# Layer norm statistics: one aggregate per 128-token tile in place of six small instructions per sequence

## The chip, the cores and the metric

The kernel runs on one core of one Trainium2 chip. The metric is the device time of one execution in microseconds; the time before is the median of three runs, 1145.09 us (1144.57 to 1146.99). TensorE is called PE in the profile, VectorE DVE, ScalarE ACT, GpSimd POOL, SyncE SP.

## The reference, cut to what matters

Eight sequences of 512 token numbers pass through three stages, with residual additions around the second and third. Every vector has 128 features. The three stages:

- **Token stage**: an embedding gathered from a table, a position code, one softmax attention over the sequence, a layer norm, a feed-forward layer with GELU, a second layer norm with the same gain and bias.
- **Tower**: four layers, each a layer norm, a causal linear attention with 8 heads over buckets of 64 tokens, a second layer norm, and a feed-forward layer.
- **Gated experts**: a layer norm, 8 logits per token, the two largest of them, and 8 feed-forward experts, all computed for both weights.

The operation that the change is about stands in all three:

```
def layer_norm(z, g, b):
    mu = jnp.mean(z, axis=-1, keepdims=True)
    var = jnp.mean((z - mu) ** 2, axis=-1, keepdims=True)
    return (z - mu) * jax.lax.rsqrt(var + EPS) * g + b
```

## The kernel before

Tokens lie on the 128 partitions. A sequence is four tiles of 128 tokens by 128 features (`T = 4`), and sequences are handled in pairs: in every helper `s` is 0 or 1, the half of the pair, with its own buffers and semaphores. There are four pairs, and most stages are loops over pairs on each engine. The order of work on an engine is written out by hand, and engines are tied by semaphores that count up (`wait_ge`, `then_inc`). On one engine too, an instruction that reads what the one before it wrote waits on a semaphore: `Steps.done` increments a counter and waits for it.

**A layer norm's statistics** are taken by `stats` on DVE (from L614). It issues four `bn_stats` (L618), one per tile; each writes six numbers per token: count, mean and sum of squared deviations of the even and of the odd features. Then six instructions on 128x4 values, four tiles at once, join the two halves: `st_sum` (L622), `st_dif` (L623), `st_m2` (L624), a wait, `st_nmean` (L627, the mean negated), `st_dd` (L628), a wait, `st_var` (L630), which signals `stats_ready`. With a `count`, a wait on `next_rstd` stands before `st_nmean`, so that the numbers of the norm before are not overwritten while GpSimd reads them. `carry_wait` (L612) is a memset of one column that takes a wait ahead of the first `bn_stats`.

**GpSimd** then runs `pool_rstd` (L316 to L321): `st_ve` = variance + epsilon, a wait, the power -0.5 (about 1 us), a wait, `nb` = negated mean times that. VectorE or ScalarE normalise with these two numbers per token (L635, L1081).

`stats` is called 80 times: 8 after the token attention (`attn_stats`, inside the next pair's `token_attention`), 16 in the token feed-forward (`tok_sum` and `tok_out_stats`), 32 behind the tower's attention (`attn_residual`, then `x_stats`) and 24 behind its feed-forward (`ff_residual`). The eight norms ahead of the experts go another way: DVE issues only the `bn_stats` (`gate_stats`, L821 to L826), and GpSimd does the joining in twelve small instructions (`gate_norm`, L533 to L543; two large ones follow).

**Orders that matter here.** In the tower's attention loop DVE runs, for each pair: `attended(0)` of the pair before, `queries(0)`, `queries(1)`, `attended(1)`, then for each half `attn_residual`, `masked`, `x_stats`. So the second half's statistics stand directly ahead of the next `attended(0)`, which ends in `nrm` (L877) that PE's transposes wait for. In the same loop GpSimd runs for each half first `contexts` (six additions, `cm`, L458), then `back_rstd`. At the end of a layer's attention GpSimd goes on to split weights for the experts (L358, L361). In the token feed-forward DVE runs `tok_sum` of both halves, `tok_gain` of both (L635, L641), `split_input` of the next pair (L647, L649), whose `x_lo` starts PE's next matmuls, `tok_out_stats` of both, `tok_out` of both. In the experts DVE runs two 128x512 operations per unit (L998, L1017), and the `gate_stats` of the next sequence behind unit 2; PE issues three fp32r matmuls per unit and the down projection L1552 or a split one.

## Time and profile before

| what | value |
| --- | --- |
| median of three runs | 1145.09 us (1144.57 to 1146.99) |
| profiled execution, its own time | 1147.19 us |
| span of the profile of it | 1145.4 us |
| PE busy | 1051.7 us (92%), 5408 instructions |
| DVE busy | 871.3 us (76%), 2428 instructions |
| ACT busy | 722.7 us (63%), 1280 instructions |
| POOL busy | 657.4 us (57%), 961 instructions |
| chain that ended last | PE 66%, DVE 15%, issue 9%, POOL 6%, ACT 2% |

Busy shares are means over stages that are limited by different engines. The chain is followed back from the last instruction, at each step to what released it or to the instruction before it on its engine. In a timeline each row is a start, a duration, the engine, the line and the operation with what it writes and reads; "x3" joins three instructions into one row, and a bracket at the end gives idle time before the row and what ended it. DVE and ACT pipeline neighbouring instructions, so a row's end can lie behind the start of the next.

### The profile page before, as it was taken

Reading aid. Unit: us, or ns where it says so; the run is one execution under the profiler, and the core shown is the slowest. Engines: PE = TensorE matmul, PEld = TensorE weight load, DVE = VectorE, ACT = ScalarE, POOL = GpSimd, SP = SyncE. Lnnn points to the kernel's source line nnn. Section 1 sums busy time; section 2 is a strip of 40 time slices with the busy share of each in tenths; the row PEclk is TensorE's granted clock in tenths of the full one; section 3 lists DMA queues with packets and bytes.
Section 4 is the critical chain, followed back from the end, with each engine's and each line's share of the span. In section 5 each row is a group of like instructions: output and inputs, shape, how many; then the busy total and the mean of one; then the engine's idle time right before and its main releaser. Section 6 shows DMA issues by size and latency. Waiting matters only on the chain.

```text
span 1145.4 us, 19566 instructions
## 1 busy us (share of the span) xinstructions
PE 1051.7 (92%) x5408; PEld 751.3 (66%) x5408; DVE 871.3 (76%) x2428; ACT 722.7 (63%) x1280; POOL 657.4 (57%) x961
## 2 busy tenths in 40 slices
PE   5998888698998899898998989899999999999998
PEld 3766655576667766776667756576767666676765
DVE  2777888888766886588757773488888888888886
ACT  2333555465565545655565645588888788888886
POOL 7633367775318642475318641477776767677755
PEclk9999999799999999999999999999999999999999
DMA  5100000000000010000000000000000000000000
GB/s 169 36 0 0 0 1 19 1 0 12 26 19 1 0 38 0 20 0 12 25 19 1 0 1 0 1 1 10 1 9 0 9 0 9 6 3 9 0 10 9
DMA packets 9329, 13.74 MB, mean 12 GB/s; under 512 B 1344, under 2 KB 6848, under 8 KB 9152
## 3 DMA queue, kind: packets, MB, share of 16 engines
q1 hardware_dynamic: 8256, 11.08, 3.2%
q0 software_dynamic: 1024, 2.10, 0.7%
q8 instruction: 19, 0.31, 0.1%
q14 instruction: 30, 0.25, 0.1%
HBM read 11.08 MB, written 2.10 MB: 12 GB/s over the span
## 4 chain that ended last, share of the span: by engine, by line
PE 66%; DVE 15%; issue 9%; POOL 6%; ACT 2%; DVEq 0%; DMA 0%; POOLq 0%; ACTq 0%
PE ps L1552 12%; PE ps L1335 7%; PE ps L263 5%; PE ps L1515 5%; PE ps L1516 5%; PE ps L1517 5%; PE ps L1426 3%; PE ps L1385 2%; PE ps L1305 2%; PE ps L1306 2%; PE ps L1307 2%; PE ps L1531 2%; PE ps L1530 2%; PE ps L1532 2%; DVE st L618 2%
## 5 line engine op out<-in xcount | busy, mean ns | idle before, releaser
L1222 ACT ACTIVATE ps<-ps,c_moe 128x512 f32<-128x512 f32 x256 | 169.1, 661 | 61.5 <-DVE hT L998 59.9
L998 DVE TENSOR_TENSOR hT<-ps,rb 128x512 f32<-128x512 f32 x256 | 175.3, 685 | 38.2 <-PE ps L1517 32.6
L1223 ACT ACTIVATE pr<-hT,c_moe 128x512 f32<-128x512 f32 x256 | 182.8, 714 | 0.0
L1335 PE MATMUL ps<-g,w_f 128*128 128x512 f32 x320 | 164.3, 595 | 0.0
L1515 PE MATMUL ps<-x_hi,w_up_hi 128*128 (+1 forms) x256 | 157.8, 616 | 1.6 <-issue 1.6
L1107 ACT ACTIVATE g<-ps,w_f 128x512 f32<-128x512 f32 x160 | 108.2, 689 | 61.6 <-PE ps L1307 61.3
L319 POOL TENSOR_TENSOR st_ve<-st_var,eps_t 128x4 f32<-128x4 f32 x80 | 16.7, 209 | 196.8 <-DVE st_var L630 196.8
L458 POOL TENSOR_TENSOR cm<-cm 128x136 f32<-128x136 f32 x192 | 91.0, 474 | 64.9 <-DVE cm L863 51.4
L1305 PE MATMUL ps<-x_hi,w_hi 128*128 128x512 f32 x160 | 101.7, 636 | 12.6 <-DVE x_lo L649 12.6
L1516 PE MATMUL ps<-x_lo,w_up_hi 128*128 (+1 forms) x256 | 100.7, 393 | 0.0
L1517 PE MATMUL ps<-x_hi,w_up_lo 128*128 (+1 forms) x256 | 100.7, 393 | 0.0
L1017 DVE TENSOR_TENSOR kT<-ps,pr 128x512 f32<-128x512 f32 x128 | 87.8, 686 | 8.8 <-ACT pr L1223 6.9
L1017 DVE TENSOR_TENSOR qT<-ps,pr 128x512 f32<-128x512 f32 x128 | 87.7, 685 | 8.8 <-ACT pr L1223 7.2
L568 POOL TENSOR_TENSOR hid_hi<-kT,one_t 128x512 fp32r<-128x512 f32 x56 | 58.3, 1041 | 62.4 <-DVE kT L1017 62.4
L815 DVE TENSOR_TENSOR x<-ps,x 128x512 f32 (+1 forms) x64 | 44.0, 688 | 62.8 <-PE ps L263 51.1
L1552 PE MATMUL ps<-qT,w_down 128*128 128x512 f32 x176 | 90.0, 593 | 0.1
L1552 PE MATMUL ps<-kT,w_down 128*128 128x512 f32 x144 | 74.3, 597 | 1.9 <-ACT yT L1216 1.0
L571 POOL TENSOR_TENSOR hid_lo<-kT,hid_hi 128x512 fp32r<-128x512 f32 x56 | 73.0, 1304 | 4.4
L1515 PEld LDWEIGHTS ps<-x_hi,w_up_hi 128*128 128x128 f32 x256 | 48.4, 189 | 38.9 <-issue 34.5
L1065 ACT ACTIVATE hT<-ps,w_f 128x512 f32<-128x512 f32 x40 | 31.0, 778 | 66.2 <-PE ps L263 66.1
L263 PEld LDWEIGHTS ps<-con,n 128*128 128x128 f32 x352 | 43.0, 145 | 45.4 <-issue 41.3
L1516 PEld LDWEIGHTS ps<-x_lo,w_up_hi 128*128 128x128 f32 x256 | 48.4, 189 | 36.5 <-issue 32.6
(164 smaller groups left out, 2619.7 us busy)
## 6 DMA issues: line engine op xcount, KB each, us to landing
w_f<-ffn_w SPq DMA_DIRECT2D x5, 515.5 KB, 3.3
w_up<-moe_up SPq DMA_DIRECT2D x4, 512.0 KB, 3.6
out<-h_tok SPq DMA_DIRECT2D x8, 256.0 KB, 2.3
w_down<-moe_down SPq DMA_DIRECT2D x1, 1280.0 KB, 10.3
w_la<-attn_w SPq DMA_DIRECT2D x4, 257.0 KB, 2.7
w_dn<-moe_dn SPq DMA_DIRECT2D x4, 192.0 KB, 4.1
x<-emb,idx POOLq DMA_INDIRECT x32, 2.6
pos_sb<-pos SPq DMA_DIRECT2D x1, 256.0 KB, 2.9
```

The costliest lines, as they stand in the source:

```text
L263: last = pe.transpose(bank(dst)[:, t * P:(t + 1) * P], src_tile(t), ident)
L998: dve.tensor_tensor(z2[u % 2][:, :], bank(MZB[u % 4]), rb[:, turn(b)], ALU.mult).then_inc(mz2_ready, 1)
L1017: dve.tensor_tensor(hid[u % 4][:, :], bank(MZB[u % 4]), g2[u % 2][:, :], ALU.add).then_inc(mh_ready, 1)
L1107: act.activation(g[u % 4][:, :], bank(ZB[u % 4]), ACT.Gelu, bias=w_f[:, c:c + 1]).then_inc(g_ready, 1)
L1222: act.activation(bank(MZB[u % 4]), bank(MZB[u % 4]), ACT.Gelu, bias=b1)
L1223: act.activation(g2[u % 2][:, :], z2[u % 2][:, :], ACT.Gelu, bias=b1).then_inc(mg_ready, 1)
L1305: pe.matmul(dst, w1_hi[:, w], h_hi[s], start=True, stop=False)
L1335: ins = pe.matmul(bank(YB[s]), w_f[:, FF + j * P:FF + (j + 1) * P], g[u % 4][:, :], start=(j == 0), stop=(j == J - 1))
L1515: pe.matmul(dst, w_up_hi[:, w], x1_hi[:, turn(b)], start=True, stop=False)
L1516: pe.matmul(dst, w_up_hi[:, w], x1_lo[:, turn(b)], start=False, stop=False)
L1517: pe.matmul(dst, w_up_lo[:, w], x1_hi[:, turn(b)], start=False, stop=True).then_inc(mz_ps, 1)
L1552: ins = pe.matmul(bank(MYB), w_down[:, w:w + P], hid[u % 4][:, :], start=(u == 0), stop=(u == E * J - 1))
```

## The change

DVE no longer joins the halves with six instructions. Behind the four `bn_stats` it waits for the last of them (as before), then for `next_rstd` where there is a count, issues one memset (`carry_wait` into a new column) and four `bn_aggr`, one per tile, each reading the six numbers and writing mean and variance side by side into `st_mv`. The last of them signals `stats_ready`. GpSimd gets one more instruction at the head of `pool_rstd`: the mean times -1 into `st_nmean`, with no wait behind it; `st_ve` now reads the variance out of `st_mv` (every second number). In front of the experts DVE adds, behind its `bn_stats`, a wait for the last of them, the memset and four `bn_aggr`, and GpSimd's `gate_norm` falls from twelve small instructions (one of them the power, one a filler) to four. Two constant tiles become one.

```
@@ -27,8 +27,8 @@
 F_COLS = 2 * FF + 2 + J + 1
 
 
-DVE_STEPS = dict(ta=4, ta_ln=8, tf_0=4, tf_1=12, la_front=2, la_back=14, lf=4, end=1, mg=1)
-POOL_STEPS = dict(ta=4, tf_0=2, tf_1=12, la_front=10, la_back=4, lf=2, mg=9)
+DVE_STEPS = dict(ta=4, ta_ln=4, tf_0=2, tf_1=6, la_front=2, la_back=10, lf=2, end=1, mg=1)
+POOL_STEPS = dict(ta=4, tf_0=2, tf_1=12, la_front=10, la_back=4, lf=2, mg=4)
 
 
 
...
@@ -121,12 +121,10 @@
         nrm = [sb(f"nrm{s}", [P, T, P]) for s in range(2)]
         aff = [sb(f"aff{s}", [P, T, P]) for s in range(2)]
         st = [sb(f"st{s}", [P, T, 6]) for s in range(2)]
-        st_sum = [sb(f"st_sum{s}", [P, T]) for s in range(2)]
-        st_dif = [sb(f"st_dif{s}", [P, T]) for s in range(2)]
-        st_m2 = [sb(f"st_m2{s}", [P, T]) for s in range(2)]
-        st_dd = [sb(f"st_dd{s}", [P, T]) for s in range(2)]
+        st_mv = [sb(f"st_mv{s}", [P, T, 2]) for s in range(2)]
+        st_mean = [st_mv[s][:, :, 0] for s in range(2)]
+        st_var = [st_mv[s][:, :, 1] for s in range(2)]
         st_nmean = [sb(f"st_nmean{s}", [P, T]) for s in range(2)]
-        st_var = [sb(f"st_var{s}", [P, T]) for s in range(2)]
         st_ve = [sb(f"st_ve{s}", [P, T]) for s in range(2)]
         st_rs = [sb(f"st_rs{s}", [P, T]) for s in range(2)]
         tower_var = [sb(f"tower_var{s}", [P, T]) for s in range(2)]
...
@@ -316,7 +312,8 @@
             def pool_rstd(stp, s, count, rs, nb, done):
 
                 pool.wait_ge(stats_ready[s], count)
-                stp.done(pool.tensor_tensor(st_ve[s][:, :], st_var[s][:, :], eps_t[:, :], ALU.add))
+                pool.tensor_tensor(st_nmean[s][:, :], st_mean[s], minus_t[:, :], ALU.mult)
+                stp.done(pool.tensor_tensor(st_ve[s][:, :], st_var[s], eps_t[:, :], ALU.add))
                 stp.done(pool.tensor_tensor(rs, st_ve[s][:, :], mhalf_t[:, :], ALU.pow))
                 pool.tensor_tensor(nb, st_nmean[s][:, :], rs, ALU.mult).then_inc(done[s], 1)
 
...
@@ -530,18 +527,10 @@
 
                 hs = h_tok[:, seq(b), :]
                 pool.wait_ge(gst_ready, b + 1)
-                pool.tensor_tensor(st_sum[0][:, :], st[0][:, :, 1], st[0][:, :, 4], ALU.add)
-                pool.tensor_tensor(mg_m2[:, :], st[0][:, :, 2], st[0][:, :, 5], ALU.add)
-                stp.done(pool.tensor_tensor(st_dif[0][:, :], st[0][:, :, 1], st[0][:, :, 4], ALU.subtract))
-                pool.tensor_tensor(st_nmean[0][:, :], st_sum[0][:, :], mhalf_t[:, :], ALU.mult)
-                pool.tensor_tensor(st_m2[0][:, :], mg_m2[:, :], share_t[:, :], ALU.mult)
-                stp.done(pool.tensor_tensor(mg_sq[:, :], st_dif[0][:, :], st_dif[0][:, :], ALU.mult))
-                stp.done(pool.tensor_tensor(st_dd[0][:, :], mg_sq[:, :], quarter_t[:, :], ALU.mult))
-                stp.done(pool.tensor_tensor(st_var[0][:, :], st_dd[0][:, :], st_m2[0][:, :], ALU.add))
-                stp.done(pool.tensor_tensor(st_ve[0][:, :], st_var[0][:, :], eps_t[:, :], ALU.add))
+                pool.tensor_tensor(st_nmean[0][:, :], st_mean[0], minus_t[:, :], ALU.mult)
+                stp.done(pool.tensor_tensor(st_ve[0][:, :], st_var[0], eps_t[:, :], ALU.add))
                 stp.done(pool.tensor_tensor(st_rs[0][:, :], st_ve[0][:, :], mhalf_t[:, :], ALU.pow))
-                stp.done(pool.tensor_tensor(st_nb[0][:, :], st_nmean[0][:, :], st_rs[0][:, :], ALU.mult))
-                carry_wait()
+                pool.tensor_tensor(st_nb[0][:, :], st_nmean[0][:, :], st_rs[0][:, :], ALU.mult)
                 stp.done(pool.tensor_tensor(xs[:, :, :], hs, spread(st_rs[0]), ALU.mult))
                 pool.tensor_tensor(gx[:, :, :], xs[:, :, :], spread(st_nb[0]), ALU.add).then_inc(gx_ready, 1)
 
...
@@ -607,9 +596,9 @@
 
         @block.vector
         def _(dve):
-            def carry_wait():
-
-                dve.memset(scratch[:, :], 0.0)
+            def carry_wait(dst=scratch):
+
+                dve.memset(dst[:, :], 0.0)
 
             def stats(stp, s, src, count, first=None):
 
...
@@ -619,16 +608,12 @@
                     if t == 0 and first is not None:
                         ins.then_inc(first, 1)
                 stp.done(ins)
-                dve.tensor_tensor(st_sum[s][:, :], st[s][:, :, 1], st[s][:, :, 4], ALU.add)
-                dve.tensor_tensor(st_dif[s][:, :], st[s][:, :, 1], st[s][:, :, 4], ALU.subtract)
-                stp.done(dve.tensor_tensor(st_m2[s][:, :], st[s][:, :, 2], st[s][:, :, 5], ALU.add))
                 if count is not None:
                     dve.wait_ge(next_rstd[s], count)
-                dve.tensor_scalar(st_nmean[s][:, :], st_sum[s][:, :], -0.5, None, ALU.mult)
-                stp.done(dve.scalar_tensor_tensor(st_dd[s][:, :], st_dif[s][:, :], 0.25, st_dif[s][:, :],
-                                                  ALU.mult, ALU.mult))
-                dve.scalar_tensor_tensor(st_var[s][:, :], st_m2[s][:, :], 1.0 / P, st_dd[s][:, :],
-                                         ALU.mult, ALU.add).then_inc(stats_ready[s], 1)
+                carry_wait(scratch_aggr)
+                for t in range(T):
+                    ins = dve.bn_aggr(st_mv[s][:, t, :], st[s][:, t, :])
+                ins.then_inc(stats_ready[s], 1)
 
             def normalise(dst, src, rstd_of, nbias_of):
                 for t in range(T):
...
@@ -823,6 +808,11 @@
                 carry_wait()
                 for t in range(T):
                     ins = dve.bn_stats(st[0][:, t, :], tile_of(h_tok, b, t))
+                ins.then_inc(gst_seen, 1)
+                dve.wait_ge(gst_seen, b + 1)
+                carry_wait(scratch_aggr)
+                for t in range(T):
+                    ins = dve.bn_aggr(st_mv[0][:, t, :], st[0][:, t, :])
                 ins.then_inc(gst_ready, 1)
 
             def gate_top(b, src=GLB):
```

In the remaining hunks `tower_rstd` reads `st_var` as the strided view, and a wait count in the setup goes from 6 to 5.

## Rows read from the trace of the kernel before

**Rows 1.** Windows: stretch, length, then PE, PEld, DVE, ACT, POOL busy us, clock.

```profile
42.00:123.00 81.00, 73.66 (x425) 51.87 (x426) 64.51 (x195) 29.25 (x66) 29.95 (x37) 1.00 0.02 4
123.00:215.00 92.00, 69.62 (x292) 46.39 (x292) 79.72 (x313) 47.09 (x84) 52.10 (x96) 0.91 0.02 6
286.00:345.00 59.00, 57.12 (x261) 38.23 (x260) 37.82 (x148) 35.34 (x62) 16.74 (x29) 1.00 0.07 22
345.00:395.00 50.00, 44.83 (x380) 37.91 (x378) 37.44 (x125) 29.94 (x69) 36.90 (x64) 1.00 0.00 1
737.00:1135.00 398.00, 396.82 (x1541) 272.85 (x1540) 344.83 (x601) 332.63 (x531) 279.96 (x315) 1.00 0.02 5
```

**Rows 2.** Timeline, DVE: statistics behind a layer's attention, POOL idle.

```profile
278.39 0.66 DVE L618 BATCH_NORM_STATS2 st<-x 128x6 f32<-128x128 f32 x3
...
279.17 0.16 DVE L623 TENSOR_TENSOR st_dif<-st 128x4 f32<-128x4 f32 x1
279.24 0.16 DVE L624 TENSOR_TENSOR st_m<-st 128x4 f32<-128x4 f32 x1
279.44 0.17 DVE L627 TENSOR_SCALAR st_nmean<-st_sum 128x4 f32<-128x4 f32 x1
...
279.70 0.16 DVE L630 SCALAR_TENSOR_TENSOR st_var<-st_m,st_dd 128x4 f32<-128x4 f32 x1
279.78 0.69 DVE L815 TENSOR_TENSOR x<-ps,x 128x512 f32<-128x512 f32 x1
```

**Rows 3.** Timeline, DVE: statistics in the attention loop, POOL adding.

```profile
252.09 0.66 DVE L618 BATCH_NORM_STATS2 st<-x 128x6 f32 x3
...
253.74 0.44 DVE L630 SCALAR_TENSOR_TENSOR st_var<-st_m,st_dd 128x4 f32<-128x4 f32 x1
254.20 0.19 DVE L871 COPY qeps<-ps 128x32 f32<-128x32 f32 x1
```

**Rows 4.** Groups of instructions, DVE: count, busy us, mean ns.

```profile
L612 DVE MEMSET scratch<- 128x1 f32 x96 | 5.7, 59 | 0.0
...
L834 DVE MAX8 top<-ps 128x8 f32<-128x8 f32 x32 | 3.1, 159 | 0.8 <-issue 0.8
```

**Rows 5.** Timeline, POOL: small instructions of gate_norm.

```profile
789.28 0.20 POOL L533 TENSOR_TENSOR st_sum<-st 128x4 f32<-128x4 f32 x1 [0.99 <-DVE st L825]
789.43 0.20 POOL L534 TENSOR_TENSOR mg_m<-st 128x4 f32<-128x4 f32 x1
```

**Rows 6.** Waits of PE: total us, times, longest.

```profile
PE ps L1305 <- DVE x_lo L649: 12.6, 7, 4.3
...
PE ps L263 <- DVE nrm L877: 7.0, 11, 1.1
```

**Rows 7.** Timeline, PE: idle ends in a layer's attention.

```profile
255.84 0.66 PE L263 MATMUL ps<-con,nrm 128*128 128x128 f32 x4 [0.24 <-DVE nrm L877]
...
275.16 0.66 PE L263 MATMUL ps<-con,nrm 128*128 128x128 f32 x4 [1.11 <-DVE nrm L877]
...
290.03 0.50 PE L1305 MATMUL ps<-x_hi,w_hi 128*128 128x512 f32 x1 [0.83 <-DVE x_lo L649]
```

**Rows 8.** Timeline, PE: idle in the token attention.

```profile
90.91 1.22 PE L263 MATMUL ps<-con,pr 128*128 128x128 f32 x8 [1.26 <-DVE g L710]
```

**Rows 9.** Timeline, PE: idle in the token feed-forward.

```profile
173.44 0.59 PE L1305 MATMUL ps<-x_hi,w_hi 128*128 128x512 f32 x1 [4.32 <-DVE x_lo L649]
```

**Rows 10.** Timeline, POOL and DVE: what the second gain waits for.

```profile
168.21 0.33 POOL L321 TENSOR_TENSOR st_nb<-st_nmean,st_rs 128x4 f32<-128x4 f32 x1
...
168.58 2.06 DVE L635 TENSOR_SCALAR aff<-nrm,st_rs,st_nb 128x128 f32<-128x128 f32 x4
...
191.76 0.55 DVE L622 TENSOR_TENSOR st_sum<-st 128x4 f32<-128x4 f32 x1
```

**Rows 11.** Timeline, DVE then PE: one unit of the experts.

```profile
789.70 0.68 DVE L1017 TENSOR_TENSOR qT<-ps,pr 128x512 f32<-128x512 f32 x1
...
791.24 1.02 PE L1552 MATMUL ps<-qT,w_down 128*128 128x512 f32 x2
```

More of the change, by code:

```diff
@@ L107, in build @@
         scratch = sb("scratch", [P, 1])
+        scratch_aggr = sb("scratch_aggr", [P, 1])
         mark = [sb(f"mark{s}", [P, 1]) for s in range(2)]
@@ L113, in build @@
         mhalf_t = sb("mhalf_t", [P, T])
-        quarter_t = sb("quarter_t", [P, T])
-        share_t = sb("share_t", [P, T])
+        minus_t = sb("minus_t", [P, T])
         one_t = sb("one_t", [P, T])
@@ L166, in build @@
         h_lo = [x1_lo[:, s * S:(s + 1) * S] for s in range(2)]
-        mg_sq = sb("mg_sq", [P, T])
-        mg_m2 = sb("mg_m2", [P, T])
         top = sb("top", [P, T, 8])
@@ L229, in build @@
                              "xs_ready", "xs_ps"))
-        gden_ready, p1_ready = sem("gden_ready"), sem("p1_ready")
+        gden_ready, p1_ready, gst_seen = sem("gden_ready"), sem("p1_ready"), sem("gst_seen")
         x1_hi_ready, x1_ready, rb_ready, moe_hi_ready, moe_split = (
@@ L342, in _ @@
             gather(0)
-            for dst, value in ((eps_t, EPS_LN), (mhalf_t, -0.5), (quarter_t, 0.25), (share_t, 1.0 / P), (one_t, 1.0),
+            for dst, value in ((eps_t, EPS_LN), (mhalf_t, -0.5), (minus_t, -1.0), (one_t, 1.0),
                                (e_t, float(np.e))):
@@ L351, in _ @@
                     pool.memset(rstd[:, a:a + T], 1.0).then_inc(next_rstd[s], 1)
-            pool.wait_ge(setup_pool, 6 + 2 * PAIRS)
+            pool.wait_ge(setup_pool, 5 + 2 * PAIRS)
             gather(1)
@@ L414, in tower_rstd @@
                 stp.done(pool.tensor_tensor(ve, rs, rs, ALU.mult))
-                stp.done(pool.tensor_tensor(tower_var[s][:, :], ve, st_var[s][:, :], ALU.mult))
+                stp.done(pool.tensor_tensor(tower_var[s][:, :], ve, st_var[s], ALU.mult))
                 stp.done(pool.tensor_tensor(ve, tower_var[s][:, :], eps_t[:, :], ALU.add))
```

## The prediction

> **What bounds the kernel now.** I read the busy shares first: TensorE is busy most of the time, so an edit on VectorE can pay only where TensorE waits. The table of windows says where that is [rows 1]. In the experts TensorE is busy 396.8 of 398 us, in a tower feed-forward 57.1 of 59: nothing to win there. It stands idle 7.3 of 81 us in the token attention, 22.4 of 92 in the token feed-forward and 5.2 of 50 in a tower attention. Then I took the waits of TensorE by releaser, for those that VectorE ends behind a layer norm, and the timelines around them, to see whether the statistics stand in the chain that releases TensorE or beside it.
>
> **One norm's joining.** With GpSimd idle the last `bn_stats` ends at 278.39 + 0.66 = 279.05, the next work starts at 279.78 and the variance is there at 279.86 [rows 2]: the joining holds VectorE 0.73 us, and its result comes 0.81 us late. In the attention loop, while GpSimd adds, the same stretch runs from 252.75 to 254.20: 1.45 us [rows 3]; the last instruction alone grows from 0.16 to 0.44.
>
> No `bn_aggr` is in the trace. Its bounds per instruction: the memset's 0.06 us below, the `bn_stats` at 0.66/3 = 0.22 above (it reads 128 numbers per token, not 6). The nearest row is the MAX8, eight numbers in and one source: 3.1 us over 32, 0.10 us each when back to back, 0.16 from start to end [rows 4]. I take 0.10. With the memset and 0.03 us behind the wait (279.05 to the join's first start, which the before kernel pays too) the new joining holds VectorE 0.03 + 0.06 + 4 x 0.10 = 0.49 us, saving 0.24 where GpSimd is quiet and 0.96 in the loop; its result comes after 0.03 + 0.06 + 3 x 0.10 + 0.16 = 0.55, or 0.26 earlier. At 0.06 each these are 0.33 (saving 0.40) and 0.43 (0.38 earlier); at 0.22 each 0.97 (a loss of 0.24) and 1.03 (a loss of 0.22, with an end of 0.28).
>
> GpSimd pays one more instruction ahead of `st_ve`: neighbours of that size without a wait start 0.15 us apart [rows 5]. So scale and bias come 0.26 - 0.15 = 0.11 earlier. Behind the new instruction stand the power and, in the loop, the `cm` additions of the other half.
>
> The memset takes no wait of its own; the wait on `next_rstd` moves up by some 0.4 us. I cost it at nothing: it asks for a result of the norm before, which GpSimd delivers at least one large VectorE operation ahead. Were it late, all of VectorE's queue would stand.
>
> **Token attention, -1.4 us.** The last transposes wait 1.26 us for VectorE's copy [rows 8]. VectorE runs from the first statistics to that copy without idling, so both norms of the pair count: 3 pairs x 2 x 0.24.
>
> **Token feed-forward, -2.2 us.** TensorE waits 4.32 us for `x_lo` [rows 9]. VectorE's row ahead of it: two sums with statistics, two gains, the split. The second gain starts at 168.58, when GpSimd's bias ends at 168.54 [rows 10]; so the first norm counts with 0.24 and the second with 0.11: 0.35 for each of three pairs, 1.05. At the handover to the tower two pairs of output norms stand in the path, each with a first joining stretched by GpSimd (`st_sum` 0.55 for its quiet 0.17, [rows 10]): 0.26 + 0.38, less two added GpSimd instructions in a row, 0.30, is 0.34 each, 0.7 for both; two sums between them give 0.24 each, 0.5.
>
> **Tower, -3.2 us.** The statistics of the second half stand ahead of `attended(0)`, whose `nrm` TensorE waits for. The waits on `nrm` sum to 7.0 us in 11 [rows 6]; four are the ends of the layers at 1.11 each, released through GpSimd's additions, and seven are in the loops, 2.6 us, from 0.24 [rows 7]. VectorE comes 0.96 earlier, more than each is worth, so TensorE's own order and ScalarE are late next: -2.6, not 7 x 0.96. At each layer's end the extra GpSimd instruction delays the `cm` additions, uncovered: +0.15 x 4 = +0.6. The `x_lo` that follows waits for VectorE behind GpSimd's weight split, 0.83 us of TensorE [rows 7]; GpSimd comes to that split 0.24 + 0.26 - 0.15 = 0.35 earlier, bounded by 0 and the wait; I take 0.3 x 4 = -1.2.
>
> **Experts, 0.** VectorE gets 0.49 + 0.08 (waiting out its last `bn_stats`) = 0.57 us ahead of a unit whose result is ready at 790.38 and read at 791.24 [rows 11]: the slack of 0.86 covers it; without it, each of 7 sequences pays the excess. GpSimd's eight saved instructions feed transposes that come six units later.
>
> The sum: -1.4 - 2.2 - 3.2 = -6.8 us on the profiled execution's 1147.19 (span 1145.4 with 1.8 around it): 1140.4. That execution lies 2.1 above the median of 1145.09, to which I carry the difference: **1138.3 us**.
>
> **A rule against it.** Two neighbours without a wait start 0.07 apart (`st_dif` to `st_m`), two with one between them 0.20 (`st_m` to `st_nmean`) [rows 2]; two such waits, 0.26 us, are what the change really removes, since the instructions only fall from six to five. The Trainium skill, "VectorE: DVE Perf Modes", section "The DRAIN you can't avoid", says that a semaphore behind each operation of a chain costs nothing extra, the pipeline's emptying being paid anyway. The rows here disagree for 128x4 operands. By the rule only one instruction would be saved per norm, which is the second rival.
>
> **Rivals.**
>
> *The aggregate costs what a `bn_stats` costs (0.22 us).* For: both come from one family, and four are issued where four tiles went through one instruction. Against: 6 numbers, not 128. Token attention 6 x 0.24 = +1.4; feed-forward 3 x (0.24 + 0.22 + 0.15) + 2 x (0.22 - 0.38 + 0.30) + 0.5 = +2.6; loops still -2.5, as 0.97 is under 1.45; layer ends +0.6; `x_lo` 4 x 0.6 = +2.4; experts 7 x (1.05 - 0.86) = +1.3. Sum +5.8: 1150.9. Between -6.8 at 0.10 and +5.8 at 0.22 it decides from about 0.165 us for one aggregate. Chance 0.14.
>
> *The waits were free.* The joining shrinks by one instruction, 0.07, the result still comes 0.15 later by GpSimd: token attention -0.4; feed-forward 0 for the loop, 2 x (0.30 - 0.38 - 0.07) = -0.3, -0.1 for the sums; loops -2.6; ends +0.6. Sum -2.8: 1142.3. The row of 0.20 speaks against it. Chance 0.18, of which 0.13 within what can't be told from no change.
>
> *Deeper.* At 0.06 each: token attention 6 x 0.40 = -2.4; feed-forward 3 x 0.63 + 2 x 0.46 + 0.8 = -3.6; tower -2.6 + 0.6 - 4 x 0.63 = -4.5. Sum -10.5: 1134.6. The spacing of 0.07 speaks for it. Chance 0.15.
>
> **Numbers.** The forecast, between 1134.6 and 1142.8, has 0.53. A measurement can tell about 0.2%, 2.3 us, from no change: faster is under 1142.8, 0.53 + 0.15 + 0.05 = 0.73; same 0.13; slower 0.14. The range runs from 1132 (a little past 0.06 each) to 1147.5, leaving out most of the slow aggregate and the tail of the deep gain; the likeliest case alone runs from 1134.6 to 1142.8.
>
> **What would show it.** A row of `bn_aggr` at about 0.16 and four from start to start within 0.4 us; the stretch from `bn_stats` to the next work near 0.5 both in the quiet case and in the loop, with no growth while GpSimd adds; the waits on `nrm` in the loops gone, those at the layers' ends grown by 0.15; the wait on `x_lo` in the token feed-forward shorter by 0.35; the experts as long as before. It is wrong if one aggregate takes over 0.165, if it grows beside GpSimd, if the wait on `next_rstd` idles VectorE, or if a freed loop finds ScalarE equally late.

## The result, and the profile after

The changed kernel takes 1131.75 us (median of 4, 1131.04 to 1132.44) against 1145.18 (4 runs, 1144.57 to 1146.99): a ratio of 0.9872, 95% interval 0.9857 to 0.9886. Faster was forecast, but 6.8 us of it; 13.4 came, about double, and the time lies a quarter of a microsecond below the range. The profiled execution has a span of 1128.9 and an own time of 1131.04.

The new operations first: groups of instructions of the changed kernel (count, busy us, mean ns, idle ahead and what ended it).

```profile
L615 DVE BATCH_NORM_AGGREGATE st_mv<-st 128x2 f32<-128x6 f32 x320 | 30.1, 156 | 3.0 <-DVE st L607 1.2
...
L315 POOL TENSOR_TENSOR st_nmean<-st_mv,minus_t 128x4 f32<-128x4 f32 x80 | 16.0, 200 | 179.8 <-DVE st_mv L615 179.8
```

One aggregate takes 156 ns from start to end, nearly the 159 of the MAX8 [rows 4]. What counts is how closely they follow one another. VectorE's timeline with GpSimd idle (the stretch that answers [rows 2]):

```profile
270.25 0.87 DVE L607 BATCH_NORM_STATS2 st<-x 128x6 f32<-128x128 f32 x4
271.16 0.18 DVE L615 BATCH_NORM_AGGREGATE st_mv<-st 128x2 f32<-128x6 f32 x1
271.19 0.06 DVE L601 MEMSET scratch_aggr<- 128x1 f32 x1
271.26 0.28 DVE L615 BATCH_NORM_AGGREGATE st_mv<-st 128x2 f32<-128x6 f32 x3
271.45 0.66 DVE L800 TENSOR_TENSOR x<-ps,x 128x512 f32<-128x512 f32 x1
```

The last `bn_stats` ends at 270.25 + 0.87 = 271.12 and the next work starts at 271.45: 0.33 us, where the kernel before needed 0.73 and the prediction 0.49. Three aggregates last 0.28 together, so they start (0.28 - 0.16)/2 = 0.06 apart, not 0.10; and the memset lies inside the first aggregate, so its 0.06 costs nothing. In the attention loop, beside GpSimd's additions (the stretch that answers [rows 3]):

```profile
244.44 0.87 DVE L607 BATCH_NORM_STATS2 st<-x 128x6 f32 x4
245.35 0.18 DVE L615 BATCH_NORM_AGGREGATE st_mv<-st 128x2 f32<-128x6 f32 x1
...
245.44 0.28 DVE L615 BATCH_NORM_AGGREGATE st_mv<-st 128x2 f32<-128x6 f32 x3
245.71 0.19 DVE L861 COPY qeps<-ps 128x32 f32<-128x32 f32 x1
```

The `bn_stats` end at 244.44 + 0.87 = 245.31, the next work starts at 245.71: 0.40 us against 1.45 before. The aggregates' own rows, 0.18 and 0.28, are as long as in the quiet stretch: no growth beside GpSimd. TensorE's waits by releaser (total us, times, longest; they answer [rows 6]):

```profile
PE ps L1406 <- POOL cm L455: 11.1, 9, 1.5
...
PE ps L1295 <- DVE x_lo L634: 8.2, 5, 3.3
...
PE ps L259 <- DVE nrm L867: 4.4, 4, 1.1
```

The seven waits on `nrm` (the normalised tiles) in the loops are gone; the four at the layers' ends are left. Those on `x_lo` fell from 12.6 in 7 to 8.2 in 5.

**Where the time went.** Layers are counted from 0 here; layers 1 and 2 are the body of one loop, so layer 2 starts behind a jump back. "Handover" is the stretch from the token stage's last `x_hi` to the tower's first `qeps`. The same rows of VectorE start at these times (us) in two profiled executions of each kernel, the second ones from the experiments:

```
start of the row                      before  before  after   after
qT, second of the first pair           22.45   21.67   21.60   23.26
x_hi, first of the token ff           125.07  124.31  121.64  123.31
qeps, first of the tower              219.49  218.30  211.86  213.00
x_hi, last of layer 1                 450.34  449.13  439.47  440.49
qeps, first of layer 2                478.87  477.30  465.77  466.79
x_hi, last of layer 3                 709.48  707.90  692.57  693.60
h_tok, last result of the experts    1141.79 1140.20 1125.36 1126.63
```

From the second row less the first, and so on, with the mean of each kernel's two: token attention -2.6, token feed-forward with the handover -4.3, tower -9.1, of which -2.05 at the start of layer 2 alone (between the last `x_hi` of layer 1 and the first `qeps` of layer 2), experts +0.6, start-up +0.4. Their sum is -15.0, the distance of the mean spans (1144.6 and 1129.55). Inside the tower the rows of each layer give `x_lo` -0.69 (four times, -2.75), the layers' ends +0.17 (+0.7), the starts of layers 1 and 3 -0.3 and the attention loops -4.8 in all. Predicted were -1.4, -2.2, and for the tower -2.6 + 0.6 - 1.2 = -3.2.

### The profile page after: what moved, and what is told of

Same layout as the page of the kernel before. It is cut to its first block, busy times and chain, and to the rows that moved or that the text cites. A ratio compares the mean times of both kernels' runs of the same rounds, so it can differ in the third digit from the quotient of the medians.

```text
span 1128.9 us, 19391 instructions
## 1 busy us (share of the span) xinstructions
PE 1047.8 (93%) x5408; PEld 750.6 (66%) x5408; DVE 822.6 (73%) x2388; ACT 721.2 (64%) x1280; POOL 653.5 (58%) x976
## 4 chain that ended last, share of the span: by engine, by line
PE 54%; POOL 20%; issue 15%; DVE 8%; POOLq 1%; ACT 1%; DMA 0%; DVEq 0%
PE ps L1542 12%; POOL cm L455 8%; PE ps L1325 5%; PE ps L1505 5%; PE ps L1506 5%; PE ps L1507 5%; POOL rstd L317 4%; PE ps L259 3%; POOL x L327 3%; PE ps L1522 2%; PE ps L1520 2%; PE ps L1521 2%; PE ps L1295 2%; PE ps L1297 2%; PE ps L1296 2%
## 5 line engine op out<-in xcount | busy, mean ns | idle before, releaser
L315 POOL TENSOR_TENSOR st_nmean<-st_mv,minus_t 128x4 f32<-128x4 f32 x80 | 16.0, 200 | 179.8 <-DVE st_mv L615 179.8
L557 POOL TENSOR_TENSOR hid_hi<-qT,one_t 128x512 fp32r<-128x512 f32 x40 | 41.6, 1040 | 58.2 <-DVE qT L1007 58.2
```

## The experiments

Each was timed against the kernel before on the same chip. The experiments came in four groups, each on another chip, with 1146.7 to 1147.1 us for the kernel before, so between groups ratios are compared. Theory at the outset: the aggregate was priced too high, and a wait of TensorE is worth more than its idle row. Rival: most of the gain is something else, above all an idle of VectorE called "issue" (it waits for nothing that the profile shows) in the trace of before at layer 2's start.

### The change in one part of the kernel only

Token stages alone (tower and gate keep the six instructions):

```diff
+NEW = dict(ta=True, tf=True, tower=False)
-                pool_rstd(stp, s, count, st_rs[s][:, :], st_nb[s][:, :], ln_rstd)
+                pool_rstd(stp, s, count, st_rs[s][:, :], st_nb[s][:, :], ln_rstd, new)
```

> Aggregates in the token stages alone; the tower and the gate keep the six instructions. Theory (the price of an aggregate was mis-sized, 0.06 us start to start with the memset hidden, so a quiet norm saves 0.40): the trace of the changed kernel is 2.6 us shorter in the token attention and 4.2 in the token feed-forward, so 1145.2 - 6.8 = 1138.4. By the prediction's terms (-1.4 - 2.2) 1141.6. By the rival that most of the gain is in the tower's code and not in the norms (a stall of VectorE's issue at the layer loop's start, 2.2 us) also about 1141 to 1142, and the stall of 3.17 us is then in this kernel's trace, as its tower is the old one.

Tower alone, with `NEW = dict(ta=False, tf=False, tower=True)`:

> Aggregates in the tower's norms alone; token stages and gate keep the six instructions. Theory: what is left of the 13.4, 6.6 us, so 1138.6, and each turn of the attention loop is shorter than before by the idle on nrm and some 0.2 us more for each wait (0.56 where the row showed 0.32). By the prediction's term (-3.2) 1142.0, a turn shorter by the idle alone. By the stall rival it depends on the program's length at that point: with the tower's instructions fewer, the stall goes and the time is near 1138, with the attention loop's turns shorter by the idle alone.

Measured: tokens 1142.03 (ratio 0.9967, 0.9954 to 0.998), tower 1139.74 (0.9943, 0.993 to 0.9955). The tower's time, -6.5 by ratio, reads like the 6.6 us of the theory, but its rows show 9.4 between the tower's first `qeps` and its last `x_hi`, with no "issue" idle. The tokens' time, -3.8, reads like the prediction's -3.6, but its profile does not: between the rows of the table it is 2.6 us shorter in the token attention and 4.7 in the token feed-forward, as the theory says, and then loses 1.7 at layer 2's start against the first profile of before, where VectorE shows 3.23 us of "issue" and TensorE's granted clock is at 0.5 behind it (466 to 473 us). Against the first profile of before the two profiles' gains add up to 15.6 us, the whole change's two profiles to 16.4 and 15.1; the two ratios add up to 10.3 only. The executions of one kernel differ by 2 to 4 us here with their mean granted clock (0.984 to 0.991), and both profiled ones were the shortest of theirs. So the split is shown by the rows and not by the two times.

### The predicted price put back

```diff
+                for t in range(3):
+                    dve.bn_aggr(spare[s][:, t, :], st[s][:, t, :])
                 for t in range(T):
                     ins = dve.bn_aggr(st_mv[s][:, t, :], st[s][:, t, :])
```

> All of the change, with three more aggregates per norm into a spare tile: the joining holds VectorE 0.33 + 3 x 0.06 = 0.51 us, which is the 0.49 that the prediction took. Theory (price, and TensorE waits worth more than their idle): 0.18 x (6 in the token attention + 3 x 2 in the feed-forward + 4 at the handover + 4 at the layers' x_lo) = 3.6 us are given back: 1135.4; the other 2.9 us of the miss stay, as the loops' waits stay away. If the price alone was missed: 1138.3, the prediction's own time. If neither (the gain is no matter of the joining's length): 1131.8 to 1132.5.

Measured: 1138.38 (0.9933, 0.992 to 0.9946). VectorE's timeline of this kernel, a quiet norm:

```profile
274.57 0.66 DVE L608 BATCH_NORM_STATS2 st<-x 128x6 f32<-128x128 f32 x3
275.28 0.18 DVE L616 BATCH_NORM_AGGREGATE spare<-st 128x2 f32<-128x6 f32 x1
...
275.50 0.35 DVE L618 BATCH_NORM_AGGREGATE st_mv<-st 128x2 f32<-128x6 f32 x4
275.76 0.66 DVE L803 TENSOR_TENSOR x<-ps,x 128x512 f32<-128x512 f32 x1
```

The joining holds VectorE 275.76 - 275.23 = 0.53 us. The time is the predicted one to a tenth, which would speak for "the price alone"; the stages say that this is a coincidence. The token attention is 1.4 us shorter than before, just as the prediction had it for this price: that term's method was right. The handover is 1.2 shorter, also as predicted, though by a path that the prediction had too short (below). But the feed-forward's turns are 0.7 longer (1.05 shorter predicted): two of them hold a stretch with TensorE's granted clock at 0.5 (123.5 to 126.9 and 154.2 to 157.6 us), where each profile of the kernel before and of the changed one has one such stretch there. Layer 1's loop gains 1.55 like the changed kernel's 1.56, each `x_lo` 0.3 (as predicted), and 2.65 us of "issue" are back at layer 2's start. Lower and higher terms cancel.

### GpSimd's extra instruction doubled, and taken away

Doubled, into a spare tile:

```diff
                 pool.tensor_tensor(st_nmean[s][:, :], st_mean[s], minus_t[:, :], ALU.mult)
+                pool.tensor_tensor(spare[s][:, :], st_mean[s], minus_t[:, :], ALU.mult)
```

> All of the change, with the negation on GpSimd issued twice per norm (the second into a spare tile): GpSimd's part of every layer norm but the gate's is 0.15 us longer. By the prediction's steps this is paid where GpSimd's result is waited for: 3 x 0.15 in the feed-forward's second norm, 2 x 0.30 at the handover, 4 x 0.15 at the layers' ends, 4 x 0.15 at x_lo: 2.25 us, 1134.0. Rival (GpSimd lies beside VectorE's and TensorE's work everywhere): 1131.8, with the waits at the layers' ends as they are, 1.1 us.

Taken off the path:

```diff
-                pool.tensor_tensor(st_nmean[s][:, :], st_mean[s], minus_t[:, :], ALU.mult)
-                stp.done(pool.tensor_tensor(st_ve[s][:, :], st_var[s], eps_t[:, :], ALU.add))
+                pool.tensor_tensor(st_ve[s][:, :], st_var[s], eps_t[:, :], ALU.add).then_inc(stp.sem, 1)
+                if negate:
+                    pool.tensor_tensor(st_nmean[s][:, :], st_mean[s], minus_t[:, :], ALU.mult)
+                pool.wait_ge(stp.sem, stp.base + stp.n)
...
-                    ins = dve.tensor_scalar(dst(t), src(t), rstd_of(t), nbias_of(t), ALU.mult, ALU.add)
+                    ins = dve.tensor_scalar(dst(t), src(t), rstd_of(t), nbias_of(t), ALU.mult, op)
```

> All of the change, with GpSimd's negation out of the way: inner norms and the gate's subtract mean x rstd and negate nothing; the tower's norms issue the variance's addition first and negate while its semaphore is on the way. GpSimd's part of a norm is some 0.15 us shorter. If the extra negation cost what the one more did in the padded kernel (1138.4 against 1131.8), up to 6 us are won: 1126. By the prediction's places (3 x 0.15 + 2 x 0.30 + 4 x 0.15 + 4 x 0.15) 2.25: 1129.5. If GpSimd lies beside other work by now: 1131.8.

Measured: doubled 1138.37 (0.9926, 0.9913 to 0.9938), far over the 1134.0; without it 1130.70 (0.9861, 0.9845 to 0.9877), 1.85 us below the changed kernel beside it (1132.55), with intervals that overlap. In the doubled kernel the token feed-forward and handover, from the first `x_hi` to the first `qeps` of the tower, are as long as in the first profile of before (94.5 and 94.4 us; 90.2 and 89.7 in the changed kernel's). TensorE's timeline of the doubled kernel shows a part of it:

```profile
172.59 0.79 PE L1297 MATMUL ps<-x_hi,w_hi 128*128 128x512 f32 x1 [2.82 <-DVE x_lo L636]
173.18 0.63 PE L1298 MATMUL ps<-x_lo,w_hi 128*128 128x512 f32 x1
```

and so does its window 150 to 180 us (length, busy us and count of PE, PEld, DVE, ACT and POOL, granted clock, DMA share, GB/s):

```profile
150.00:180.00 30.00, 24.83 (x81) 15.58 (x80) 23.97 (x98) 12.68 (x22) 20.40 (x49) 0.83 0.00 0
```

The changed kernel's products behind the same wait in its first profile, and its window:

```profile
170.31 0.50 PE L1295 MATMUL ps<-x_hi,w_hi 128*128 128x512 f32 x1 [3.28 <-DVE x_lo L634]
170.64 0.40 PE L1296 MATMUL ps<-x_lo,w_hi 128*128 128x512 f32 x1
```

```profile
150.00:180.00 30.00, 24.64 (x98) 15.69 (x97) 26.89 (x114) 16.02 (x30) 21.20 (x50) 1.00 0.00 0
```

Products of 0.40 us became 0.63: TensorE ran at the lower of its levels behind the wait in the one, at 1.00 in the other. That alone is no mark of the doubled instruction, as the second profile of the changed kernel shows the same fall behind the same wait (0.94 in this window). What differs is how often it happens: ahead of the handover the granted clock is at 0.5 in three stretches in the doubled kernel (124.1 to 127.6, 154.9 to 158.3, 171.9 to 178.8 us), in two of 3.4 us in the kernel without the instruction, in one of 3.4 us in each profile of the changed kernel. In the changed kernel's own two profiles the step between two `x_hi` rows that holds the fall at 124 us takes 10.91 us, and without a fall 9.27.

Taken step by step between the `x_hi` rows against the changed kernel's second profile, the doubled kernel is 4.8 us longer: 3.5 in the three steps with falls, and 0.25, 0.25 and, at the handover, 0.8 in the others, 1.3 in all. The prediction's places come to 1.05 there (3 x 0.15 + 2 x 0.30). In the kernel without the instruction the same three are shorter by 0.17, 0.12 and 0.87 than in the changed one, and two steps with falls longer by 1.4. So in these stages GpSimd's 0.15 us costs about what the prediction priced, and most of the doubled kernel's excess there stands in steps with falls of the clock; why they are more was not tested.

### The changed kernel and the kernel before, once more

> The changed kernel once more, for a second profile. If the gains are of the program, the same places show them: no fall of the granted clock in the token feed-forward's third pair (0.5 in the kernel before at 174 us, 1.00 in the changed one), none and no issue idle of VectorE at layer 2's start, gaps to the kernel before of 2.6 us over the token attention, 4.2 over the token feed-forward, some 2.2 at layer 2's start and 1.0 to 2.3 per layer; time 1131.8 to 1132.5. If they are accidents of one execution, the places differ.

> The kernel before once more, for a second profile: its first profiled execution was 2.1 us above the median. If the 3.17 us of issue idle at layer 2's start is of the program, it is here again, with TensorE's clock at 0.5 behind it; if the first profile's excess lay in the start-up (gaps of -0.85 in one profile of the changed kernel, +0.81 in the other), the start of the token attention moves and the stages behind it are as long as before.

Measured: 1132.55 (0.9876, 0.986 to 0.9893) and 1146.46 (0.9992, 0.9983 to 1.0002). Their starts stand in the table above. The gains per stage repeat to some 0.5 us. What does not repeat is the place of the clock's fall in the token stages: 124.1 to 127.5 us in the first profile of the changed kernel, 171.5 to 174.9 in the second; 173.7 to 177.1 and 154.8 to 158.2 in those of before. The expected 1.00 in the third pair failed: that fall is no property of either kernel. The "issue" idle is: 2.84 us here, 3.17 in the first profile of before, none in the changed kernel's two. VectorE's row in this second profile of before, and of the DMA queues in its stretch 461 to 467 us the one for instructions (packets, MB, share of 16 engines' time):

```profile
465.87 0.69 DVE L851 TENSOR_REDUCE qmax<-ps 128x32 f32<-128x512 f32 x1 [2.84 <-issue]
```

```profile
q14 instruction: 2, 0.02, 1.0%
```

### What brings that idle back

48 memsets in the program (three spots of 16) in VectorE's idle time of the feed-forward; in the layers that are the loop's body, in the first layer (ahead of the loop), in the last (behind it), and 16 in one spot of the first layer:

```diff
                         ff_residual(pair - 1, 1)
+                    if not first and not last:
+                        for i in range(16):
+                            dve.memset(pad[:, i:i + 1], 0.0)
                     if not last_pair:
```

> All of the change, with 48 small memsets (three spots of 16) put into VectorE's idle time in the feed-forward of the two layers that are one loop body. Theory A (VectorE's program of the layer loop has become short enough that the jump back costs nothing: the kernels with 3.2 and 2.7 us of issue idle at layer 2's start are those with the longer body): the idle of 2.6 to 3.2 us is back at layer 2's start, TensorE's granted clock falls behind it, and the time is 1134 to 1136. Theory B (that idle is an accident of an execution, or of the tower's old instructions): no idle, 1131.8 to 1132.5; the memsets themselves lie in idle rows of 2.07 us.

> The same 48 memsets in the first layer's feed-forward, ahead of the loop. Theory A: no idle at layer 2's start, 1131.8 to 1132.5, as the loop body has its length. If it is the program's total length or the place of the body in it that counts, the idle comes here as in the kernel padded inside the loop: 1134 to 1136.

> All of the change, with the 48 memsets in the last layer's feed-forward, behind the layer loop. If the idle at layer 2's start hangs on where the loop's body lies in VectorE's program, it stays away: 1131.8 to 1132.6. If it hangs on the program's total length, it is back with some 3 us in its row, and the time is 1134 to 1135.

> All of the change, with only 16 memsets, in the first layer's first feed-forward, ahead of the loop. If the place of the loop decides with a sharp step, 16 either leave the idle away (1131.8 to 1132.6) or bring all of it (3 us in its row, 1134 to 1135); if it grows with the number of instructions fetched, about a third of it, 1 us, shows.

Measured: inside the loop 1134.92 (0.9901, 0.9884 to 0.9918), ahead of it 1134.41 (0.989, 0.9874 to 0.9907), behind it 1131.66 (0.9865, 0.985 to 0.988), 16 ahead 1132.33 (0.9871, 0.9856 to 0.9886). The first theory, the length of the loop's body, falls with the second of these; the total length falls with the third. VectorE's row and the instruction queue with 48 ahead of the loop (stretch 453 to 459 us):

```profile
458.78 0.69 DVE L842 TENSOR_REDUCE qmax<-ps 128x32 f32<-128x512 f32 x1 [3.35 <-issue]
```

```profile
q14 instruction: 2, 0.02, 1.3%
```

The same row with 48 behind the loop; in its stretch 447 to 457 us the instruction queue moves nothing:

```profile
453.93 0.69 DVE L842 TENSOR_REDUCE qmax<-ps 128x32 f32<-128x512 f32 x1 [0.91 <-PE ps L1372]
```

All profiles fall in two classes: the kernel before (twice, and once more with the products of constants below), the one with the tower's old instructions, the one with seven aggregates and the two with 48 memsets ahead or inside have 2.65 to 3.35 us of "issue" at the jump back to the loop's start, with packets of instructions moved beside it; the others, 16 ahead among them, have neither. That fits an idle that hangs on where the loop's code begins and ends in VectorE's program, all or nothing. What it costs differs. Against the changed kernel, the stretch from the last `x_hi` of layer 1 to the first `qeps` of layer 2 is longer by 0.9 us with seven aggregates and by 1.6 with 48 memsets inside, where the granted clock stays at 1.00 behind the idle; by 2.05 in the kernel before, 3.3 with 48 ahead and 3.9 with the tower's old instructions, where it falls to 0.5 for 3.4 to 6.9 us. The Trainium skill, "Runtime: NRT & Kernel Launch", section "Instruction fetch mechanics", says that a taken branch to code which the engine no longer holds makes it fetch that code by DMA before it goes on. The instruction queue's packets agree, though the view does not name the engine that they are for.

### The loop's joining put back

```diff
+                for i in range(fill):
+                    dve.tensor_copy(pad[:, i, :], pos_sb[:, 0:T, :].rearrange("p t d -> p (t d)"))
                 carry_wait(scratch_aggr)
...
-                        x_stats(back, s, pair - 1, k_of(pair - 1))
+                        x_stats(back, s, pair - 1, k_of(pair - 1), fill=2)
```

> All of the change, with two copies of 128x512 put ahead of the aggregates of the attention loops' statistics alone (x_stats in the loop): the joining there goes from 0.41 back to about 1.3 us (1.45 before the change), token stages, layer ends and feed-forwards as in the changed kernel. Theory (a wait of TensorE costs its idle row and some 0.2 us more, as the transposes that it holds up lose their overlap with the products ahead): the waits on nrm come back, and each turn of the loop grows by its idle plus 0.2, as it shrank by 0.56 where the row showed 0.32; over the loops 3 to 5 us: 1135 to 1137. Rival (a wait costs what its row shows): the growth equals the idle rows, 2.0 to 2.6: 1134 to 1134.5.

Measured: 1135.98 (0.9901, 0.9886 to 0.9916), by ratio 2.9 to 3.3 us over the changed kernel: between the rival's 2.0 to 2.6 and the middle of the theory's 3 to 5, so the rows have to tell. TensorE's waits on `nrm`:

```profile
PE ps L260 <- DVE nrm L870: 6.4, 11, 1.1
```

Its timeline over one turn of the loop:

```profile
346.24 0.34 PE L1409 MATMUL ps<-zero_ctx,qT 128*64 128x144 f32 x1 [0.75 <-ACT v L1145]
...
360.05 0.66 PE L260 MATMUL ps<-con,nrm 128*128 128x128 f32 x4 [0.28 <-DVE nrm L870]
...
363.19 0.34 PE L1409 MATMUL ps<-zero_ctx,qT 128*64 128x144 f32 x1 [0.75 <-ACT v L1145]
```

The same turn of the changed kernel, and of the kernel before:

```profile
344.67 0.34 PE L1406 MATMUL ps<-zero_ctx,qT 128*64 128x144 f32 x1 [0.75 <-ACT v L1142]
...
356.00 2.19 PE L1368 MATMUL ps<-w_la,hT 128*128 128x128 f32 x16
358.02 0.60 PE L259 MATMUL ps<-con,nrm 128*128 128x128 f32 x4
...
361.10 0.34 PE L1406 MATMUL ps<-zero_ctx,qT 128*64 128x144 f32 x1 [0.75 <-ACT v L1142]
```

```profile
353.47 0.34 PE L1416 MATMUL ps<-zero_ctx,qT 128*64 128x144 f32 x1 [0.75 <-ACT v L1152]
...
367.58 0.66 PE L263 MATMUL ps<-con,nrm 128*128 128x128 f32 x4 [0.58 <-DVE nrm L877]
...
370.71 0.34 PE L1416 MATMUL ps<-zero_ctx,qT 128*64 128x144 f32 x1 [0.75 <-ACT v L1152]
```

16.95 against 16.43 us: a turn costs 0.52 more where its idle row shows 0.28. In the kernel before the same turn took 17.24, 0.81 more, with a row of 0.58; all seven turns that held such a wait there are longer than in the changed kernel by their row and 0.21 to 0.24 us more, 4.2 us together where the rows sum to 2.6. The excess is in the transposes: they take 0.66 us behind a wait, where without one they take 0.60 and start at 358.02, inside the product ahead of them, which ends at 358.19. The seven loop waits are back with 6.4 - 4.4 = 2.0 us, and layer 1's attention loses 1.4 us of the 1.56 that the change had gained in it: 1.05 in the two turns with a wait, and 0.27 in the stretch behind the last turn.

### TensorE kept busy ahead of three waits

```diff
+            def warm(dst, n):
+                for i in range(n):
+                    pe.matmul(dst, w1_hi[:, 0:P], w1_hi[:, 0:512], start=True, stop=True)
```

> The kernel before, with products of constants on TensorE ahead of three of its waits (8 for x_lo in the token feed-forward, 16 and 18 for the two contexts at the handover), so that it is busy in the idle that precedes a fall of its granted clock. The clock then stays at 1.00 there: contexts of 1.19 us instead of 2.15 and transposes of 0.60 instead of 1.11, twice in the chain, 2.9 us; with the third pair's fall some 1 us more: 1142 to 1143. If the clock falls all the same, or the handover's chain does not run through these products, 1146.

> The changed kernel with the same products of constants. If the clock had no part in the gain, this kernel stands as far from the kernel before with them as the two without them do, 13.4 to 14.6 us, and comes to some 1129. If a part of the gain was that TensorE's clock falls for a shorter time at the handover (200 to 218 us before, 196 to 209 after), the distance between the two shrinks by 1 to 2 us.

Measured: before 1146.33 (0.9996, 0.9987 to 1.0005), after 1130.74 (0.9857, 0.9842 to 0.9872): 15.6 apart, no less than without them. That speaks against a gain from the clock's falls, though not strongly. At the handover the clock is at 0.5 for 17.1 us in both profiles of before and for 13.7 in both of the changed kernel; with the products 10.3 us of that are left in the kernel before and 3.4 in the changed one. The kernel before missed its expectation, as idles of 4.05 and 1.88 us were left ahead of its contexts, the first context still took 2.15 us and its window 200 to 220 us has a clock of 0.74. In the changed kernel the products cover more. Its first context at the handover and its window 194 to 214 us, first without (second profile), then with the products of constants:

```profile
198.81 2.15 PE L1390 MATMUL ps<-v,yT 64*128 64x136 f32 x14 [4.53 <-DVE pr L842]
```

```profile
194.00:214.00 20.00, 10.38 (x68) 8.70 (x67) 16.95 (x66) 7.78 (x18) 15.20 (x33) 0.66 0.00 1
```

```profile
196.79 1.16 PE L1397 MATMUL ps<-v,yT 64*128 64x136 f32 x14 [1.61 <-DVE pr L842]
```

```profile
194.00:214.00 20.00, 14.06 (x99) 11.84 (x98) 16.99 (x64) 7.37 (x18) 14.97 (x33) 0.91 0.01 2
```

With the leaner GpSimd as well:

> The kernel without the negation on the path (1130.7) with the products of constants that keep TensorE's clock up at the handover (1130.7 with the changed kernel's GpSimd). If the two gains are of different places they add up: 1129. If both were the same executions' better clock and nothing more: 1130.7.

Measured: 1129.62 (0.9847, 0.9833 to 0.986), all five runs between 1129.4 and 1130.25. The kernel with 48 memsets behind the loop, which has the changed kernel's time, took 1131.15 to 1132.32 on the same chip; by ratio this one is 2 to 3 us faster than the change, the fastest kernel of this study. Its token feed-forward and handover are 1.1 us shorter than with the products alone.

## Why the prediction was wrong

**Where it went.** By stage, in us; "0.06 each" is the rival that the prediction called deeper, measured is the mean of two profiles of each kernel:

```
                              predicted   0.06 each   measured
token attention                  -1.4        -2.4        -2.6
token feed-forward, turns        -1.05       -1.9        -1.3
handover to the tower            -1.2        -1.7        -2.9
attention loops                  -2.6        -2.6        -4.8
layers' ends                     +0.6        +0.6        +0.7
x_lo behind the layers' ends     -1.2        -2.5        -2.75
layer 2's start                   0           0          -2.05
starts of layers 1 and 3          0           0          -0.3
experts                           0           0          +0.6
sum                              -6.8       -10.5       -15.4
```

The start-up differs by +0.4 between the profiles, which makes it -15.0; the medians lie 13.4 to 14.6 apart.

**The price of the aggregate failed.** It was taken at 0.10, from the MAX8 [rows 4], plus 0.06 for the memset ahead. It is 0.06 from start to start, which is the lower bound the prediction had named and near the 0.07 of neighbours without a wait [rows 2], and the memset runs inside the first aggregate. A quiet norm saves 0.40, not 0.24. Three terms were sized with it: at 0.06 the column gives the token attention and `x_lo` nearly as measured, and with the price put back by three spare aggregates the token attention came to the predicted -1.4 and `x_lo` to the predicted -0.3 per layer. The row that was nearest by shape was the wrong one; the row of two small neighbours without a wait was the better.

**The handover's path was too short.** Its -1.2 counted four joinings. In the trace of before VectorE runs six ahead of the second `pr` that TensorE waits for (`st_sum` at 182.94, 185.47, 191.76, 193.74, 198.86 and 202.51 us): the sums of two pairs and the output norms of one. As an estimate, six at the quiet saving of 0.40 are 2.4 of the 2.9; at the 0.20 that seven aggregates leave (0.73 - 0.53) they are the 1.2 measured there. That the sum's four gave 1.2 as well is luck. TensorE's wait, before and after:

```profile
204.76 2.15 PE L1400 MATMUL ps<-v,yT 64*128 64x136 f32 x14 [7.38 <-DVE pr L852]
```

```profile
197.89 2.15 PE L1390 MATMUL ps<-v,yT 64*128 64x136 f32 x14 [5.27 <-DVE pr L842]
```

In the second profiles it is 7.69 and 4.53; the next wait, on `cm`, fell from 6.0 to 5.1 in both. The feed-forward's turns, at -1.3, came out between the two columns, so the -4.3 of both stages lies near the sum of the second column by two differences that partly cancel.

**The loops' waits failed next.** The prediction took them at the idle of their rows, 2.6 us [rows 6, 7]. The loops became 4.8 shorter, 4.2 of it in the seven turns that held a wait: each was worth its row and 0.21 to 0.24 us of the transposes' overlap and length. The loop with its joining put back shows the same excess, 0.52 against 0.28. The mechanism stood: all seven are gone and VectorE comes earlier than each is worth, since three aggregates more leave layer 1's gain at 1.55.

**A term was missing.** The jump back to the layer loop's start made VectorE wait 2.8 to 3.2 us; fewer instructions in its program took that away, which made the stretch 2.05 shorter. In the trace of before this stood as one idle row, with packets on the instruction queue beside it, and the prediction read neither:

```profile
467.40 0.69 DVE L851 TENSOR_REDUCE qmax<-ps 128x32 f32<-128x512 f32 x1 [3.17 <-issue]
```

It could not have told from that trace alone that the change would remove it: 16 instructions more do not bring it back, 48 do.

**What stood.** Four aggregates from start to start within 0.4 us; no growth beside GpSimd; GpSimd's instruction 0.15 (it and the next start at 271.62 and 271.77 us behind the quiet norm above); the loops' waits on `nrm` gone; the +0.15 at the layers' ends, as +0.17 on `attended`, though the row of the wait on `nrm` did not grow (4.4 us in 4 after) while the wait on `cm` grew, from 8.8 in 7 to 11.1 in 9 (10.3 in 8 in the second profile). No idle row of VectorE names the wait on `next_rstd`.

**The rivals.** The slow aggregate is ruled out by the 0.06. "The waits were free" gave 0.07 per joining; 0.40 is measured. The Trainium skill, "VectorE: DVE Perf Modes", section "The DRAIN you can't avoid", on which that rival rested, is not borne out for operands of 128x4: five instructions without a wait between them need 0.33 us, six with two waits needed 0.73. The deeper rival had the right price and was still 2.9 us short of the 13.4, by the loops, the handover and layer 2's start.

**GpSimd.** That its extra instruction costs 0.15 at a few places is borne out in size by the rows: doubled, it costs 1.3 us in the token feed-forward and handover outside the steps with falls of the clock (1.05 priced) and 0.13 at each layer's end (0.15). It was too low for `x_lo` (1.25 for the four, 0.6 priced) and in the token attention (0.6, priced at nothing). The rest of the doubled kernel's 6 us is above all the 3.5 in steps with falls, a cost that the prediction has no term for.

**Open.** The experts are 0.5 to 0.7 us longer in both profiles of the changed kernel. The distance to before grows evenly there, by 0.7 to 0.8 us from the first `hT` to the last; in the two half-changes, whose gate keeps its old instructions, it grows by 1.3, so such a growth does not need the gate's new instructions; no run tells what it comes from. The ratios of the two half-changes add up to some 3 to 4 us less than the whole, their profiles do not; which of their executions the difference comes from was not looked into. How much of the handover's -2.9 belongs to the 3.4 us less at half clock was not separated.

## What to carry to other kernels

Price small operations without a wait between them by how closely neighbours without a wait start, not by the nearest shape, and look first at the waits inside such a chain (no run here took out the waits alone). A wait of TensorE in a loop is worth its idle row and the overlap that the held operation loses; measure that by the length of a turn with and without the wait. Read the idle rows called "issue" behind a loop's jump: here 48 instructions more ahead of the loop's end brought some 3 us of idle back, of which 1.6 to 3.3 us reached that stretch's length, and 16 brought none.

## What the runs showed that was not expected

- An aggregate's latency is that of a MAX8 (156 and 159 ns), yet four of them with the memset hold VectorE for 0.33 us, and the memset is not seen in it.
- An execution's clock falls are not fixed: behind the same wait of 3.28 us on `x_lo`, the granted clock of the window 150 to 180 us was 1.00 in one execution of the changed kernel and 0.94 in the other, where it fell to 0.5 behind that wait.
- At the handover to the tower TensorE ran at half its clock for 13.6 to 17.1 us in every kernel without the products of constants, with contexts of 2.15 us for 1.16; filling much of two idles of some 5 us brought the window's clock from 0.66 to 0.91, for about 2 us of time by ratio (0.9857 against 0.9876, with intervals that overlap).
